# Moving convolutions, products with B, PSUM copies and the first attention scores in a four-layer kernel

**Trace summary.** One profiled execution on the slowest core, in us unless ns is written; L12 is line 12 of the kernel. 1 busy time (PEld: TensorE's weight loads), 2 busy tenths in 40 slices (PEclk: granted clock), 3 DMA queues, 4 the chain that ended last, 5 costly groups with the idle time before them and its releaser, 6 DMA issues.

```text
span 709.8 us, 9386 instructions
## 1 busy us (share of the span) xinstructions
PE 614.4 (87%) x2894; PEld 456.9 (64%) x2900; DVE 510.5 (72%) x1059; ACT 355.0 (50%) x720; POOL 401.8 (57%) x384
## 2 busy tenths in 40 slices
PE   4678687866687688999999899999999989999996
PEld 3433344523344466877778678788888767877785
DVE  4478899889986768786898869976876475444322
ACT  2667876647132493448635485355445552333331
POOL 1036578677489566777768777677856222222222
PEclk9979999978898899999999999999999999999998
DMA  9600011000000000000000000200000100210001
GB/s 318 250 1 1 0 59 60 0 0 1 0 0 1 0 1 0 1 1 1 2 0 1 1 2 1 89 2 1 1 0 1 55 35 26 64 46 24 1 0 60
DMA packets 8064, 19.68 MB, mean 28 GB/s; under 512 B 1416, under 2 KB 4872, under 8 KB 7248
## 3 DMA queue, kind: packets, MB, share of 16 engines
q1 hardware_dynamic: 7936, 18.73, 7.5%
q0 software_dynamic: 80, 0.36, 0.2%
HBM read 18.04 MB, written 1.05 MB: 27 GB/s over the span
## 4 chain that ended last, share of the span: by engine, by line
PE 41%; DVE 17%; issue 6%; POOL 3%; ACT 3%; POOLq 0%; DVEq 0%; ACTq 0%
PE ps L391 15%; PE ps L726 6%; PE ps L609 5%; PE ps L634 5%; PE ps L645 4%; DVE hs L1243 3%; DVE rr L1215 2%; PE ps L621 2%; PE ps L597 2%; PE ps L712 1%; ACT work L909 1%; POOL work L1407 1%; DVE stage L1237 1%; DVE stage L1235 1%; DVE work L1259 1%
## 5 line engine op out<-in xcount | busy, mean ns | idle before, releaser
L909 ACT ACTIVATE work<-ps,hs,rq 128x256 f32<-128x256 f32 x128 | 71.1, 559 | 112.4 <-DVE hs L1248 110.2
L1407 POOL TENSOR_TENSOR work<-work,bcz 128x512 f32<-128x512 f32 x64 | 82.2, 1294 | 54.6 <-DVE work L1081 54.6
L1483 POOL TENSOR_TENSOR rK<-work,rK 128x512 fp32r<-128x512 f32 (+1 forms) x28 | 36.0, 1287 | 96.3 <-ACT rK L957 96.3
L464 PE MATMUL ps<-work,nwin 128*128 128x512 f32 x128 | 74.6, 671 | 12.5 <-DVE stage L1087 9.0
L1452 POOL TENSOR_TENSOR work<-work 128x512 f32<-128x512 f32 x64 | 66.6, 1041 | 25.1 <-ACT work L902 24.8
L1081 DVE TENSOR_TENSOR_SCAN work<-ps,work 128x512 f32<-128x512 f32 x64 | 76.9, 1211 | 4.8 <-ACT ps L809 4.7
L391 PE MATMUL ps<-rA 128*128 128x512 f32 (+1 forms) x304 | 78.9, 393 | 1.1 <-DVE x L1264 1.1
L1472 POOL TENSOR_TENSOR work<-work,hs 128x512 f32<-128x512 f32 x64 | 66.7, 1043 | 11.8 <-DVE hs L1253 11.8
L645 PE MATMUL ps<-G,work 128*128 128x256 f32 x256 | 67.6, 387 | 4.3 <-DVE work L1259 4.0
L1243 DVE TENSOR_REDUCE hs<-ps 128x2 f32<-128x512 f32 x64 | 43.9, 686 | 37.5 <-PE ps L609 37.1
L634 PE MATMUL ps<-work,ctxn 128*128 128x256 f32 x256 | 67.3, 386 | 0.0
(11 more groups left out here) (221 smaller groups left out, 1367.4 us busy)
## 6 DMA issues: line engine op xcount, KB each, us to landing
bcz<-in_moe SPq DMA_DIRECT2D x14, 384.0 KB, 3.0
stage<-in_w SPq DMA_DIRECT2D x2, 1024.0 KB, 8.9
G<-in_Wo SPq DMA_DIRECT2D x1, 2048.0 KB, 10.5
stage<-in_Wq SPq DMA_DIRECT2D x1, 2048.0 KB, 7.8
x<-in_x SPq DMA_DIRECT2D x1, 1024.0 KB, 7.5
cstage<-in_Wk SPq DMA_DIRECT2D x1, 1024.0 KB, 4.6
work<-in_WvT SPq DMA_DIRECT2D x1, 1024.0 KB, 6.7
out<-work SPq DMA_DIRECT2D x4, 256.0 KB, 2.2
```

Source lines behind the costliest of these rows:

```text
L464: pe.matmul(ps[:, Y_BANK, :], nwin[:, P - CH - CH * jj:2 * P - CH - CH * jj], hC[n % HC], start=(jj == 0), stop=(jj == JT - 1)).then_inc(s ...
L909: act.activation(Pb[n % 4][:, qt, :], ps[:, n % 2, qt * S:qt * S + S], ACT.Exp, bias=hs[:, n % 4, 2 + qt:3 + qt], scale=rq[:, (n // GRP) % ...
L1407: pool.tensor_tensor(hC[n % HC], hb[n % HB], Cs[hf], ALU.mult).then_inc(s["hc_done"], 1)
```

**Old kernel.**

| What | Value |
|---|---|
| median of 3 (lowest to highest) | 709.61 us (709.08 to 711.1) |
| profiled execution, its span | 711.6 us, 709.8 us |
| busy: TensorE, VectorE, ScalarE, GpSimd | 614.4, 510.5, 355.0, 401.8 us |
| scans (VectorE), x64 | 1211 ns each, first at 42.3 us, last at 219.6 us |
| states times C (GpSimd), x64 | 1294 ns each |
| VectorE busy at 160 to 200 us | 9.69, 9.72, 9.86, 9.88 of every 10 us |
| TensorE busy at 220 to 240 us | 6.72 and 5.77 of every 10 us |
| granted TensorE clock, mean | 0.957 of full speed |

**Computes.**

```python
# layer 1: Mamba-like, hidden states are ctx (4, 256, 128), gate z is layernorm(x)
xc = causal_conv(in_proj_w @ ctx, conv_w)          # folded into 4 taps of matmuls
u = silu(xc + conv_b)
delta = softplus(dt_proj_w @ (x_proj_w[:8] @ u) + dt_proj_b)
state = state * exp(delta * A) + (delta * u) * B_t # scan over 256 positions, 16 states
y = (sum_n state_n * C_n + D * u) * silu(z)
x = x + tanh(g_xattn[0]) * y.T
# layer 2: x += tanh(g_ffn[0]) * bitlinear(gelu(gelu(bitlinear(layernorm(x)))))
# layer 3: x += tanh(g_xattn[1]) * attention, 16 heads of 128, q and k RMS-normalised
# layer 4: x += tanh(g_ffn[1]) * mixture of experts (8 experts, top 2, one shared)
```

**Patch.** The third and fourth convolution move behind chunk 0's product, and their Silu outputs and two of the gate's behind the first softplus. GpSimd takes every second product with B in pass one (pass two keeps every fourth); there are three buffers for the product and two for the copy, in space that ctx's natural layout held, which is now loaded after the scan. Wq is loaded in two parts, the late one to its own place, and its residuals stand among the first heads. Seven PSUM evacuations go from VectorE to ScalarE. Pieces 4 to 7 stand around the scan's end, and the heads begin two positions earlier.

```diff
+DB = 3
+UC = 2
 def by_pool(n):
-    return n % 4 == 3 and n < STEPS - 4
+    return n % 2 == 1 if n < ST else n % 4 == 3 and n < STEPS - 4
+def evac_by_act(name, k):
+    return k < {"f_xqT": 1, "f_hT": 2, "piece_T": 4}[name]
 def before_heads(pos):
-    return 6.1 + (pos - 66) * 0.36
+    return 6.1 + (pos - 64) * 0.36
# FIRST_ORDER, pe:
-    ("chunk", 1, -1.9)
+    ("chunk", 1, 0.6)
-    ("piece", 4, 60), ("piece", 5, 61.5), ("piece_T", 4, 63.6), ("piece_T", 5, 65.9), ("yT", 2, 65.6), ("yT", 3, 65.8)],
+    ("piece", 4, 64.75), ("yT", 2, 65.6), ("yT", 3, 65.7), ("piece", 5, 66.0), ("piece_T", 4, 67.3), ("piece", 6, 67.2),
+    ("piece_T", 5, 68.6), ("piece", 7, 68.4)],
# FIRST_ORDER, pool:
-    ("piece", 4, 61.3), ("piece_pow", 4, 62.3), ("piece", 5, 62.8), ("piece_pow", 5, 64.3),
-    *[("wq_lo", k, 63.95 + .05 * (k - 4)) for k in range(4, 8)]],
+    ("f_stat", 1, 63.95), ("f_norm", 1, 64.9), ("piece", 4, 65.5), ("piece_pow", 4, 66.2),
+    ("scores", 0, 66.7), ("piece", 5, 66.8), ("piece_pow", 5, 67.4), ...
+    *[("wq_lo", k, 70.2 + 2.78 * (k - 4)) for k in range(4, 8)]],
# plan():
-            yield before_heads(n - 1.15), "pool_dbu", n
+            yield before_heads(n - 1.65), "pool_dbu", n
# buffers
-        dBu = [work[:, 4096 + HALF * i:4096 + HALF * (i + 1)] for i in range(2)]
+        late = ctxn[:, :, :].rearrange("p i c -> p (i c)")
+        dBu = [... for i in range(2)] + [late[:, 0:HALF]]
-        ucopy = work[:, 8704:9216]
+        ucopy = [work[:, 8704:9216], late[:, HALF:2 * HALF]]
-        Wqr = stage[:, 0:4096].rearrange("p (g k n) -> p g k n", g=4, k=2)
+        Wqr = [a.rearrange("p (g k n) -> p g k n", g=2, k=2) for a in (stage[:, 0:2048], cstage[:, 0:2048])]
# sync
-            sp.dma_start(stage[:, 0:4096], d["Wq"]).then_inc(s["ld_wq"], 16)
+            sp.dma_start(stage[:, 0:2048], d["Wq"][:, 0:2048]).then_inc(s["ld_wq"], 16)
+            sp.wait_ge(s["wkl"], 4)
+            sp.dma_start(cstage[:, 0:2048], d["Wq"][:, 2048:4096]).then_inc(s["ld_wq2"], 16)
+            sp.wait_ge(s["scan_done"], STEPS)
+            sp.dma_start(ctxn[:, :, :], d["ctx"]...).then_inc(s["ld_ctxn"], 16)
# tensor
             conv(1, 0)
-            conv(0, 1)
 ...
             chunk(0)
+            conv(0, 1)
             conv(1, 1)
# scalar
+            u_out(0)
+            z_out(range(0, 3))
+            u_out(1)
+            z_out(range(3, 6))
             act.preload_act_table_set("natural_log_exp_and_others")
 ...
             soft_relu(0)
-            B_out(0)
+            act.preload_act_table_set("silu_and_others")
+            z_out(range(6, 8))
             for part in range(4):
                 soft_hi(part)
+            u_out(2)
+            u_out(3)
+            act.preload_act_table_set("natural_log_exp_and_others")
+            B_out(0)
             C_out(0)
```

More of the change, by code:

```diff
@@ L86 @@
 END = 16 * B + 10.2
+def evac_by_act(name, k):
+    return k < {"f_xqT": 1, "f_hT": 2, "piece_T": 4}[name]
 def before_heads(pos):
-    return 6.1 + (pos - 66) * 0.36
+    return 6.1 + (pos - 64) * 0.36
 FIRST_ORDER = {
-    "pe": [("B", 1, 9.6), ("C", 1, 9.7), ("chunk", 1, -1.9), ("chunk", 2, 10.6), ("chunk", 3, 21.2),
+    "pe": [("B", 1, 9.6), ("C", 1, 9.7), ("chunk", 1, 0.6), ("chunk", 2, 10.6), ("chunk", 3, 21.2),
            *[("G", g, 32.6 + .9 * g) for g in range(4)],
@@ L111 @@
             ("f_up", 0, 42.3), ("f_square", 0, 43.4), ("f_up", 1, 45.3), ("f_square", 1, 46.4),
-            ("c_lnT", 0, 53.1), ("piece", 2, 54.6), ("c_lnT", 1, 56.1), ("piece", 3, 57.6), ("piece", 4, 60.6), ("piece", 5, 62.1),
+            ("c_lnT", 0, 53.1), ("piece", 2, 54.6), ("c_lnT", 1, 56.1), ("piece", 3, 57.6), ("piece", 4, 65.2), ("piece", 5, 66.5), ("piece", 6, 67.6),
+            ("piece", 7, 68.9), ("f_xqT", 0, 40.8), ("f_hT", 0, 48.1), ("f_hT", 1, 51.2),
+            ("piece_T", 0, 47.1), ("piece_T", 1, 49.9), ("piece_T", 2, 58.1), ("piece_T", 3, 59.4),
             *[("wq_hi", k, 62.7 + .05 * (k - 4)) for k in range(4, 8)]],
@@ L122 @@
             ("c_stat", 1, 53.2), ("c_lnT", 0, 53.6), ("c_xn", 1, 54.5), ("piece", 2, 56.2), ("c_lnT", 1, 56.5), ("piece_T", 2, 58.1),
-            ("piece", 3, 58.6), ("piece_T", 3, 59.4), ("piece", 4, 61.7), ("piece", 5, 63.3), ("piece_T", 4, 65.5), ("piece_T", 5, 66.3),
-            ("y_out", 3, 65.3), ("y_gate", 3, 65.4), ("x1", 2, 66.2), ("x1", 3, 66.4)],
+            ("piece", 3, 58.6), ("piece_T", 3, 59.4), ("f_norm", 1, 64.6), ("f_quant", 1, 65.9), ("piece", 4, 65.95), ("piece", 5, 67.2),
+            ("piece_T", 4, 67.6), ("piece", 6, 68.5), ("piece_T", 5, 68.9), ("piece", 7, 69.6),
+            ("y_out", 3, 65.3), ("y_gate", 3, 65.4), ("x1", 2, 65.8), ("x1", 3, 65.85)],
     "pool": [*[("wk_lo", g, 29.6 + .8 * g) for g in range(4)], *[("wq_lo", k, 40.3 + 1.1 * k) for k in range(4)],
@@ L127 @@
              ("f_peak", 0, 44.6), ("f_peak", 1, 47.6), ("c_stat", 0, 50.5), ("c_stat", 1, 53.3), ("piece", 2, 55.5), ("piece_pow", 2, 56.7),
-             ("piece", 3, 58.2), ("piece_pow", 3, 59.3), ("piece", 4, 61.3), ("piece_pow", 4, 62.3), ("piece", 5, 62.8), ("piece_pow", 5, 64.3),
-             *[("wq_lo", k, 63.95 + .05 * (k - 4)) for k in range(4, 8)]],
+             ("piece", 3, 58.2), ("piece_pow", 3, 59.3), ("f_stat", 1, 63.95), ("f_norm", 1, 64.9), ("piece", 4, 65.5), ("piece_pow", 4, 66.2),
+             ("scores", 0, 66.7), ("piece", 5, 66.8), ("piece_pow", 5, 67.4), ("piece", 6, 68.2), ("piece_pow", 6, 68.8), ("piece", 7, 69.0), ("piece_pow", 7, 69.9),
+             *[("wq_lo", k, 70.2 + 2.78 * (k - 4)) for k in range(4, 8)]],
 }
@@ L271, in build @@
         wdt = work[:, 3584:4096].rearrange("p (k e) -> p k e", k=2)
-        dBu = [work[:, 4096 + HALF * i:4096 + HALF * (i + 1)] for i in range(2)]
+        late = ctxn[:, :, :].rearrange("p i c -> p (i c)")
+        dBu = [work[:, 4096 + HALF * i:4096 + HALF * (i + 1)] for i in range(2)] + [late[:, 0:HALF]]
         hb = [work[:, 5120 + HALF * i:5120 + HALF * (i + 1)] for i in range(HB)]
         hC = [work[:, 6656 + HALF * i:6656 + HALF * (i + 1)] for i in range(HC)]
-        ucopy = work[:, 8704:9216]
+        ucopy = [work[:, 8704:9216], late[:, HALF:2 * HALF]]
         def past_first(a):
@@ L331, in build @@
         s = {}
-        for name in ("ld_ctxT ld_wc ld_x ld_sel ld_xp ld_small ld_w ld_ctxn ld_wq ld_wk ld_wo ld_wv ld_moe0 ld_moe1 ld_moe2 "
+        for name in ("ld_ctxT ld_wc ld_x ld_sel ld_xp ld_small ld_w ld_ctxn ld_wq ld_wq2 ld_wk ld_wo ld_wv ld_moe0 ld_moe1 ld_moe2 "
                      "ld_moe3 ld_esel ld_out dve_chain "
@@ L335, in build @@
                      "ld_dt wdt_mm wdt_evac bc_evac pre_done dabs drelu dexp done_1p dln dcorr ddelta dhi_done dlo_done "
-                     "wabs wsum_done iw_done wq_step wq_done nacol_done gate_done "
+                     "wabs wsum_done iw_done wq_step wq_done nacol_done gate_done gkq_done "
                      "dbc_done ubc_done exp_done dbu_done ucopied dbu_pool scan_done hc_done nsum_done yevac yg_done yT_done x1_done "
@@ L364, in _ @@
             sp.dma_start(wraw[1], d["w2"]).then_inc(s["ld_w"], 16)
-            sp.dma_start(ctxn[:, :, :], d["ctx"].rearrange("b (h p) c -> p (b h) c", p=P)).then_inc(s["ld_ctxn"], 16)
             sp.dma_start(gw[:, :, :], d["gw"]).then_inc(s["ld_ctxn"], 16)
@@ L374, in _ @@
             sp.wait_ge(s["wq_done"], 1 + QUANT // 3)
-            sp.dma_start(stage[:, 0:4096], d["Wq"]).then_inc(s["ld_wq"], 16)
+            sp.dma_start(stage[:, 0:2048], d["Wq"][:, 0:2048]).then_inc(s["ld_wq"], 16)
+            sp.wait_ge(s["wkl"], 4)
+            sp.dma_start(cstage[:, 0:2048], d["Wq"][:, 2048:4096]).then_inc(s["ld_wq2"], 16)
+            sp.wait_ge(s["scan_done"], STEPS)
+            sp.dma_start(ctxn[:, :, :], d["ctx"].rearrange("b (h p) c -> p (b h) c", p=P)).then_inc(s["ld_ctxn"], 16)
             sp.wait_ge(s["x2_done"], NT)
@@ L454, in _ @@
             pe.wait_ge(s["wabs"], 2)
-            pe.wait_ge(s["u_done"], 3)
-            pe.matmul(ps[:, 1, 0:2], ones[:, :], wsum[:, :], start=True, stop=True).then_inc(s["wsum_done"], 1)
+            pe.wait_ge(s["u_done"], 1)
+            pe.matmul(ps[:, 0, 0:2], ones[:, :], wsum[:, :], start=True, stop=True).then_inc(s["wsum_done"], 1)
             C_proj(0)
@@ L747, in _, with u_out @@
             act.copy(wdt, ps[:, 4:6, 0:DI]).then_inc(s["wdt_evac"], 1)
-            gated_tiles = ((0, 1, 2), (3, 4, 5), (6, 7), ())
-            for n, (et, hf) in enumerate(CHUNKS):
+            def u_out(n):
+                et, hf = CHUNKS[n]
                 act.wait_ge(s["conv_done"], n + 1)
@@ L752, in _, with z_out @@
                                bias=ec[:, et, 0:1]).then_inc(s["u_done"], 1)
+            def z_out(tiles):
                 act.wait_ge(s["znb"], 1)
-                for i in gated_tiles[n]:
+                for i in tiles:
                     act.activation(sz[:, i, :], x[:, i, :], ACT.Silu, bias=nb8[:, i:i + 1], scale=rstd[:, i:i + 1]
```

(73 more changed lines are left out.)

**Estimate beforehand.** The prediction took the first 236 us, ahead of a head loop bound by TensorE, as what the change shortens, with VectorE busiest in pass one. Its terms, 5 + 2 + 3.5 + 4 = 14.5 us, gave 695 us, range 686 to 704.

**Effect.** New time over old: 0.9865, so faster.

The changed kernel takes 700.26 us, against 709.82 us for the kernel before in the same comparison: 9.56 us less, a ratio of 0.9865 with a 95% interval of 0.9848 to 0.9883. It is faster, clear of noise though by less than the 2% of a verdict, and about two thirds of the forecast 14.5 us.

The account below looks back on a forecast made before the run.

Parts of the forecast that it names:

- That a lead at the head loop reaches the end: Attention heads, whose loop keeps TensorE nearly always busy: what is won before them should move the end by as much.
- The start: First scan: with two convolutions behind chunk 0, softplus starts some 5 us earlier; first scan expected 5 us earlier.
- Pass one: Pass one: eight products with B leave VectorE, 0.69 us each, 5.5 us in all, of which 2 us were counted.
- The doubt that GpSimd's 1.28 us would set the pace: Pass one: three GpSimd operations per two steps, 3.84 us against VectorE's 3.1, make GpSimd the limit where no softplus is due.
- Pass two: Pass two: ScalarE, which has room, takes seven PSUM evacuations, some 4.5 us of VectorE; 3.5 us counted.
- The end of the scan: Between last scans and first scores: 5.42 us of late Wq residuals on GpSimd go into the head loop; 4 us counted.

**Why the prediction was right in direction and too large.**

The main cause: the kernel is 9.56 us faster (ratio 0.9865) because the work ahead of the head loop ends some 10 us earlier (10.5 us at head 2), through three parts: the softplus begins ahead of the third and fourth convolution, GpSimd makes eight more products with B, and ScalarE takes seven PSUM copies from VectorE. With all three put back and the rest of the change kept, the time was 709.60 us, a ratio of 0.9982 to the kernel before.

**That a lead at the head loop reaches the end** was right. Head 2 was 10.5 us earlier than before, head 63 10.2 us, and the span of the profiled execution ended 11.0 us earlier.

**The start, put at 5 us,** was right in its mechanism (the softplus begins at 22.20 instead of 27.91 us) and near in size for the first scan, 6.2 us earlier, but the second scan was only 3.3 us earlier. The step that failed: the prediction saw that chunk 1 went behind the first broadcasts on TensorE, but not that its absolute value still stood ahead of the second decay in ScalarE's order. ScalarE waited 3.08 us at it, and VectorE 3.02 us for the decay. With the old start put back alone the kernel took 705.99 us, 4.5 us more than the change by the ratios (0.9928 against 0.9865); of that 1.65 us were there at the second scan, and the rest came later, at scans 12 and 53, in stretches at a lower granted clock. With the absolute value moved behind the decays the second scan was 3.6 us earlier still, but half of that was gone at scan 3, where VectorE waited 1.76 us for a decay that now stood behind the moved instructions, and the rest by scan 12, when eight products ran at a granted clock of 0.57 instead of 1.00. The time was 704.47 us, 2.6 us more by the ratios (0.9902 against 0.9865).

The two further table switches cost 1.28 us each in the trace, with ScalarE's neighbouring instructions within 0.02 us of the load (32.74 to 32.76 us). The Trainium skill, "ScalarE: Activation LUTs", section "What ACT_TABLE_LOAD costs", gives 1283 ns for the load, which the trace bears out, and 2.66 us with a drain, which does not show at these two switches; here the measured 1.28 us counts.

**Pass one, put at 2 us,** was right in its mechanism and somewhat too small. The lead grew by 3.1 us from scan 1 to scan 32 (3.3 to 6.4). With GpSimd's old share put back alone the kernel took 705.33 us, 3.6 us more by the ratios. Of the delay of 3.9 us at scan 31 of that run, 1.65 us were there at scan 1, where chunk 1's product ran at a granted clock of 0.50; about 2.3 us came from the steps after it, mostly in jumps of 0.6 us. The doubt that GpSimd's 1.28 us would set the pace was not borne out: from 40 to 112 us it was busy 59.4 of 72 us, and waited 4.7 us for VectorE's scans and 8.8 us for ScalarE's copies. VectorE's products with B took 0.68 us (0.69 us before), and fifteen of GpSimd's sixteen took 1.26 to 1.29 us. The one left met another product of VectorE, with both inputs in SBUF:

```profile
87.43 1.14 DVE L1149 TENSOR_TENSOR stage<-stage,bcz 128x512 f32<-128x512 f32 x1
...
87.99 1.72 POOL L1459 TENSOR_TENSOR ctxn<-ctxn,bcz 128x512 f32<-128x512 f32 x1
```

VectorE's line, which began while GpSimd was still at a product with C, took 1.14 us there (1.15 us in the kernel before) and 0.69 us at 212.79 us; so each engine took some 0.45 us longer where the two met. The Trainium skill, "Perfetto Trace Analysis", section "Optimizing Scalar/DVE Operations", advises moving work off a saturated VectorE, but warns that GpSimd shares a read port with it, so that this might not help; here the trace agrees with the advice, and the warning shows at one of the sixteen products (1.72 us).

**Pass two, put at 3.5 us,** was near in size. The lead grew by 4.0 us from scan 32 to scan 53. With the seven copies back on VectorE the kernel took 706.42 us, 4.8 us more by the ratios: 2.0 to 2.6 us within the scan, and 1.5 us more from head 2 to head 3, a stretch that ran at a granted clock of 0.72 instead of 1.00; about 0.9 of the 1.5 us was won back by head 5. So the copies themselves are 2.0 to 2.6 of the 4.0 us, and the size was met in part by something else: with all three parts put back the lead over the kernel before still grew by 1.1 us from scan 32 to scan 53.

**The end of the scan, put at 4 us,** is the step that failed most. The prediction read 13 us between the last scans and the first scores, with 5.42 us of late Wq residuals in them, as a wait that the head loop would be spared. The first scores did come 22.4 us earlier (209.23 against 231.63 us), and it brought nothing. Head 1 stands in VectorE's order behind the second batch's feed-forward chain, and head 2 behind pieces 4 to 7, before the change as after it. Pieces 4 and 5 were moved from about the scan's end to behind it: VectorE's sums for them stood at 216.75 and 221.21 us before, with the last scan at 219.65 us, and at 218.72 and 223.83 us after, with the last scan at 206.78 us. The lead fell from 12.9 us at the last scan to 10.5 us at head 2, while GpSimd waited 5.30 us for a sum on VectorE and TensorE 4.18 us for GpSimd. With the old order put back alone the last scan was 1.8 us later, head 2 was 0.5 us earlier, and the span of the profiled execution was the same, 698.8 us. That execution was the fastest of four; by the ratios (0.9887 against 0.9865) the old order took 1.6 us more, not clear of noise and less than the 4 us. What the residuals left was taken by the pieces.

So the sum of 5 + 2 + 3.5 + 4 = 14.5 us became, along the timeline, 3.3 + 3.1 + 4.0 and 0.1 us at the end of the scan, which is the 10.5 us at head 2. The terms are not independent: the three parts that matter cost 12.9 us when they are taken out one by one, and about 8.3 us (9.56 less 1.3) together. The intervals of the ratios leave the 4.6 us between the two uncertain by some 3.4 us (an estimate, from their half-widths). Part of the overlap may go with TensorE's clock, which each of the runs with a part put back had lower for a stretch. How much of the 4.6 us is clock and how much is shared waits was not separated. That the sum came as near as it did owes something to luck: the second and third part were larger along the timeline than they were put (3.1 and 4.0 us for 2 and 3.5), while the start was smaller and the last gave next to nothing.

**What to carry to other kernels.**

When work is moved later on one engine, look at every in-order engine that consumes it, and move the consumer too: here one instruction left at its old place took half of the first scan's lead. Moving it is no gain by itself: here half of the stall went to a later scan. A gap between two stages is worth only what the last of its waits is worth, so ask what the second and the third item behind the gap need; by the trace an early first head was worth nothing here. And when an engine with room takes work from the full one, take the parts out one by one and all together before saying what each gave.

**What the runs showed of the hardware that was not expected.**

TensorE's granted clock differed between kernels that do the same work in a slightly other order, and part of what small edits cost goes with it. Over the first 250 us it was 0.90 before and 0.92 after, 0.88 with chunk 1's absolute value moved, and 0.86 with all three parts put back; from 250 to 680 us it was 1.00 in all of them. At the start the lower level, 0.50 or 1.2 GHz, came after TensorE had stood idle: before the change it did nothing from 30 to 36 us and ran at 0.50 from 36 to 40 us, so that four products took 3.62 us. The changed kernel fell as well (0.51 from 34 to 36 us), but the same products come behind the broadcasts there, at 1.00, and took 1.88 us. With GpSimd's share alone put back they began at nearly the same time (37.64 against 37.72 us), but the clock was still at 0.50, and they took 3.62 us again. Of the 3.6 us that an edit saved at scan 1, the last 1.5 us were lost at scan 12, where the eight products that everything waits for fell into a stretch at 0.57. Executions of one kernel differ too: with the old order at the scan's end one took 700.55 us at a mean granted clock of 0.966, and three took 703.41 to 704.21 us at 0.960 to 0.962. So a profile of one execution shows one of several courses, and a cost read from it is to be held against the ratios.
